# Beta added batch by batch inside the scan, and attention stacks sent by way of DRAM

## What was changed

The terms of the two stacks are reordered so that equal parts follow each other in runs of three, two and one. Each batch first stores its six parts in a DRAM buffer (q's parts in order, k's in reverse), waits for all six stores, and then loads each stack with three DMAs of 48, 32 and 16 rows. The wait for a free stack buffer (batch 3) moves behind the stores, and ScalarE, before it overwrites the parts, waits for the stores in place of the stack loads. Beta is added in four GpSimd instructions of four tiles each, after the drives of units 34, 42, 50 and 58 of the scan's 64; the one before the convolutions' end goes, with the waits for it.

```diff
--- before.py
+++ after.py
@@ -32,11 +32,12 @@
 HC = HID // P
 FAR = 1024.0
 
-Q_PART = (0, 0, 0, 1, 1, 2)
-K_PART = (0, 1, 2, 0, 1, 0)
+Q_PART = (0, 1, 2, 0, 1, 0)
+K_PART = (2, 1, 0, 1, 0, 0)
 NTERM = len(Q_PART)
 
-STACK_LOADS = 2 * NTERM
+RUNS = ((0, 3), (3, 2), (5, 1))
+STACK_LOADS = 2 * len(RUNS)
 ROW_CB = NTERM * HD
 ROW_MAX = ROW_CB + 3
 ROWS_A, ROWS_B = ROW_MAX, ROW_MAX + 3
@@ -336,6 +337,7 @@
         moe.close()
 
         key_d = dram("key_d", [EDGES], F16)
+        part_d = dram("part_d", [B, 2, 3, P, N], BF16)
 
         bc_d = dram("bc_d", [2 * DS, T])
         route_d = dram("route_d", [T, ROUTE])
@@ -353,6 +355,7 @@
         turned, xT_done = sem("turned"), sem("xT_done")
         qkv_full, v_read = sem("qkv_full"), sem("v_read")
         part_cast, part_rest, parts_done = sem("part_cast"), sem("part_rest"), sem("parts_done")
+        parts_out = [sem(f"parts_out{b}") for b in range(B)]
         stack_in = [sem(f"stack_in{b}") for b in range(B)]
         ones_in, row_in = sem("ones_in"), sem("row_in")
         cb_parts, cb_turned, cb_rows, cb_in = sem("cb_parts"), sem("cb_turned"), sem("cb_rows"), sem("cb_in")
@@ -410,18 +413,22 @@
 
         def load_stacks(queue, b):
 
-            if b >= 3:
-                queue.wait_ge(expo_full, (b - 2) * H * 2)
             for part in range(3):
                 if part < 2:
                     queue.wait_ge(part_cast, 2 * b + part + 1)
                 else:
                     queue.wait_ge(parts_done, b + 1)
-                for dst, side, parts in ((k_stack, 1, K_PART), (q_stack, 0, Q_PART)):
-                    for c in range(NTERM):
-                        if parts[c] == part:
-                            queue.dma_start(dst[c * HD:(c + 1) * HD, b % 3],
-                                            qk_part[:, b % 2, side, part, :]).then_inc(stack_in[b], 16)
+                queue.dma_start(part_d[b, 0, part], qk_part[:, b % 2, 0, part, :]).then_inc(parts_out[b], 16)
+                queue.dma_start(part_d[b, 1, 2 - part], qk_part[:, b % 2, 1, part, :]).then_inc(parts_out[b], 16)
+            queue.wait_ge(parts_out[b], 16 * 6)
+            if b >= 3:
+                queue.wait_ge(expo_full, (b - 2) * H * 2)
+            for dst, side, parts in ((k_stack, 1, K_PART), (q_stack, 0, Q_PART)):
+                for first, count in RUNS:
+                    row = 2 - parts[first] if side else parts[first]
+                    queue.dma_start(dst[first * HD:(first + count) * HD, b % 3],
+                                    part_d[b, side, row:row + count].rearrange("c (e h) n -> (c e) (h n)", e=HD)
+                                    ).then_inc(stack_in[b], 16)
 
 
         @block.sync
@@ -592,14 +599,16 @@
             pool.wait_ge(mamba_in, 16 * 12)
             pool.wait_ge(ln_done, 3 * B)
 
-            nc.gpsimd.tensor_tensor(h[:], h[:], beta_sb[:].rearrange("p (o d) -> p o d", o=1)
-                                    .to_broadcast([P, NT, D]), ALU.add).then_inc(beta_added, 1)
+            def add_beta(b):
+
+                hb = h[:, b * TB:(b + 1) * TB, :]
+                nc.gpsimd.tensor_tensor(hb, hb, beta_sb[:].rearrange("p (o d) -> p o d", o=1)
+                                        .to_broadcast([P, TB, D]), ALU.add).then_inc(beta_added, 1)
+
             for b in range(2):
 
                 cols, rest, mid = slice(b * N, (b + 1) * N), c_rest[:, b, :], c_mid[:, b, :]
                 pool.wait_ge(c_rest_done, b + 1)
-                if not b:
-                    pool.wait_ge(beta_added, 1)
                 if b:
                     pool.wait_ge(c_done, 2 * b)
                 nc.gpsimd.tensor_copy(mid[64:128], rest[64:128]).then_inc(c_mid_done, 1)
@@ -648,6 +657,8 @@
             pool.wait_ge(late_c_done, B - 2)
             for u in range(DS, SCAN_UNITS):
                 drive_and_read(u)
+                if u >= 2 * DS and u % 8 == 2:
+                    add_beta((u - 2 * DS) // 8)
             pool_read_of(POOL_READS - 1)
 
             for norm, b in LAST_NORMS:
@@ -724,7 +735,7 @@
                 link(nc.scalar.activation(qk[:, b % 2, 1, :], ps[:, QKV_BANK[b] + 1, :], ACT.Identity,
                                           bias=kb_sb[:]))
                 if b >= 2:
-                    act.wait_ge(stack_in[b - 2], 16 * STACK_LOADS)
+                    act.wait_ge(parts_out[b - 2], 16 * 6)
                 nc.scalar.copy(qk_part[:, b % 2, :, 0, :], qk[:, b % 2]).then_inc(part_cast, 1)
                 act.wait_ge(part_rest, b + 1)
                 nc.scalar.copy(qk_part[:, b % 2, :, 1, :], qk_rest[:]).then_inc(part_cast, 1)
@@ -1225,7 +1236,7 @@
                     link(nc.vector.tensor_tensor(xb, xb, gamma_sb[:].rearrange("p (o d) -> p o d", o=1)
                                                  .to_broadcast([P, TB, D]), ALU.mult))
                     if b == 0:
-                        dve.wait_ge(beta_added, 1)
+                        dve.wait_ge(beta_added, B)
                     link(nc.vector.tensor_tensor(hb, hb, xb, ALU.add))
                     norm_stats(b, h)
```

## The program it belongs to

```python
h = W_emb.T[tokens] + W_pos
a = layernorm(h)                                    # attention, 8 heads of 16
q, k, v = a @ q_w.T + q_b, a @ k_w.T + k_b, a @ v_w.T + v_b
scores = einsum("bnhd,bmhd->bhnm", q, k) / 4 + col_bias   # <- operands: the stacks
h = h + (softmax(scores) @ v) @ o_w.T + o_b
h = h + expert_of_sequence(layernorm(h))            # one of 16 experts for a sequence
x = layernorm(h)                                    # mamba block, 256 channels, 16 states
xi, z = split(x @ W_in)
xc = silu(causal_conv4(xi) + conv_b)
dt, Bm, Cm = projections(xc)
state = state * exp(dt * A) + (dt * xc) * Bm        # scan over 512 steps
y = (sum_over_states(state * Cm) + xc * D) * silu(z)
h = h + (layernorm(y @ W_out + x) * gamma + beta)   # <- beta
h = h + mixture_of_16_experts(layernorm(h)) + shared_mlp(layernorm(h))
```

## Baseline

| | us |
|---|---|
| median of 3 runs | 688.56 (688.4 to 690.85) |
| profiled execution, its own time | 690.71 |
| profiled execution, span | 688.9 |
| busy: PE / DVE / ACT / POOL | 456.9 / 495.3 / 274.1 / 318.5 |
| mean granted TensorE clock | 0.824 |

### Profiler output for the unedited kernel

The page is one execution under the profiler, slowest core; times in us unless marked ns, Lnnn a source line. Parts: engine busy times, 40 slices in busy tenths (PEclk is TensorE's granted clock), DMA queues, the critical chain, the costliest instruction groups (busy, mean ns, idle before and its releaser), DMA issues. The chain is left out here.

```text
span 688.9 us, 5874 instructions
## 1 busy us (share of the span) xinstructions
PE 456.9 (66%) x1772; PEld 223.0 (32%) x1772; DVE 495.3 (72%) x891; ACT 274.1 (40%) x424; POOL 318.5 (46%) x231
## 2 busy tenths in 40 slices
PE   0511669998988773966768667776778368737940
PEld 0300212233333533322223223232225346436930
DVE  2762687887833557969999999999995647784520
ACT  0211314663755161698443333444330633412520
POOL 5840000300000404149999679999862721105872
PEclk9955756999999676858999879999999559976995
DMA  6196422520000001165334247334103940021334
GB/s 203 35 116 72 70 23 73 69 28 1 2 1 1 16 0 15 41 113 110 104 96 117 87 126 204 100 107 118 47 0 136 379 103 0 0 62 40 45 37 72
DMA packets 38052, 51.13 MB, mean 74 GB/s; under 512 B 9592, under 2 KB 24193, under 8 KB 36737
## 3 DMA queue, kind: packets, MB, share of 16 engines
q1 hardware_dynamic: 32886, 44.18, 26.0%
q0 software_dynamic: 4432, 6.43, 6.2%
q10 hardware_dynamic: 705, 0.17, 0.2%
HBM read 39.71 MB, written 5.65 MB: 66 GB/s over the span
## 5 line engine op out<-in xcount | busy, mean ns | idle before, releaser
L1582 PE MATMUL ps<-read_out,id_f 128*128 128x512 f32 x256 | 136.4, 670 | 54.4 <-DVE read_out L1190 54.4
L620 POOL TENSOR_TENSOR drive<-dtx,b_row 128x1024 f32<-128x1024 f32 x64 | 148.8, 2355 | 12.0 <-DVE dtx L1156 9.7
L1179 DVE TENSOR_TENSOR_SCAN state<-ps,drive 128x1024 f32<-128x1024 f32 x64 | 144.5, 2277 | 1.5 <-ACT ps L849 1.5
L849 ACT ACTIVATE ps<-dt,a_neg 128x511 f32<-128x511 f32 x128 | 83.0, 681 | 113.6 <-DVE state L1179 113.5
L1086 DVE TENSOR_REDUCE nmax<-ps 128x1 f32<-128x512 f32 x128 | 82.8, 687 | 33.6 <-PE ps L1434 32.1
L1582 PEld LDWEIGHTS ps<-read_out,id_f 128*128 128x128 f32 x256 | 51.7, 211 | 130.1 <-DVE read_out L1190 77.6
L783 ACT ACTIVATE probs_mem<-ps 128x1024 f32<-128x1024 f32 x64 | 62.8, 1026 | 44.0 <-PE ps L1452 43.2
L1434 PE MATMUL ps<-k_stack,q_stack 99*128 99x512 bf16 x128 | 56.3, 451 | 25.4 <-DVE nmax L1086 13.1
L1190 DVE TENSOR_TENSOR read_out<-state,ps 128x1024 f32<-128x1024 f32 x49 | 58.4, 1194 | 0.0
L548 POOL TENSOR_SCALAR vare<-mv 128x4 f32<-128x4 f32 x20 | 4.9, 245 | 98.9 <-DVE mv L945 98.4
L631 POOL TENSOR_TENSOR read_out<-state,xi 128x1024 f32<-128x1024 f32 x15 | 35.3, 2356 | 18.6 <-DVE state L1179 16.5
(11 more groups left out here) (259 smaller groups left out, 798.9 us busy)
## 6 DMA issues: line engine op xcount, KB each, us to landing
b_row<-bc_d SPq DMA_DIRECT2D x32, 512.0 KB, 4.8
w_sb<-w SPq DMA_DIRECT2D x8, 1024.0 KB, 13.2
xi<-bc_d SPq DMA_DIRECT2D x15, 256.0 KB, 3.1
k_stack<-qk_part SPq DMA_DIRECT2D x18, 128.0 KB, 5.2
q_stack<-qk_part SPq DMA_DIRECT2D x18, 128.0 KB, 6.0
probs_mem<-key_d SPq DMA_DIRECT2D x4, 512.0 KB, 6.8
b_sb<-b SPq DMA_DIRECT2D x1, 1024.0 KB, 7.6
odd_d<-zero_sb SPq DMA_DIRECT2D x1, 1024.0 KB, 5.2
```

The costliest lines, as they stand in the source:

```text
L620: nc.gpsimd.tensor_tensor(drive[:, u % 4, :].rearrange("p (k n) -> p k n", n=N), dtx[:, :, b * N:(b + 1) * N], b_row[:, u // 2 % ROW_PAIRS ...
L849: ins = nc.scalar.activation(ps[:, 2 * (u % 2) + half, 1:], dt[:, half, b * N + 1:(b + 1) * N], ACT.Exp, scale=a_neg[:, half, n:n + 1])
L1179: nc.vector.tensor_tensor_scan(state[:, u % 4, :], ps[:, 2 * (u % 2):2 * (u % 2) + 2, :].rearrange("p k n -> p (k n)"), drive[:, u % 4, :] ...
L1582: ins = mm(ps[:, 4 + half, :], id_f[:], read_out[:, u % 4, half * N:(half + 1) * N], start=False, stop=True, skip_group_check=True)
```

## On the chip

The edit saved 0.83% of the run time.

The changed kernel takes 684.25 us (median of 5 runs, 681.09 to 686.96) where the kernel before takes 688.91 (688.4 to 690.85); the ratio is 0.9917, 95% interval 0.9892 to 0.9942. The profiled execution took 686.96 us, the longest of the five, with a span of 685.2 us.

A forecast was written before the change was run, and what follows sets the result against it. The prediction took the start of attention, held by late bias rows, as the bound. From 688.6 us it subtracted 4.5 for the earlier start and added 0.3, giving about 684.4 us, 80% between 680 and 689.5.

The forecast's parts named there:

- two terms: Start of attention: bias rows land 4 us earlier, the gather may give another; end: 4.5 us of that arrives whole.
- the bias rows land at 61 to 62 us: Before the first score matmul: column-bias rows, landing near 65.7 us before, were expected 4 us earlier.
- 4.5 us of it all reach the end: From the first score to the kernel's end: the earlier start was counted as 4.5 us off the total.
- may give another: Before attention: the edge gather that held the bias product 3.9 us might add to the 4 us from the bias rows.
- attention follows its first score: Attention onward: an earlier first score moves what follows, so 4.5 us was let reach the end.
- Packets: DMA queues, about 36 to 62 us: 1 KB packets at about 115 GB/s saturate the engines; the change halves such packets.
- The time of issue: SyncE's queue: waiting for six stores puts batch 1's loads at about 58 us, when the bias rows are mostly through.
- The round trip through DRAM: Stack loads: hidden, with batch 0's stack in by about 52 us and each later one needed long after.
- Beta: Convolution stage: about 4.1 us of VectorE freed, but ScalarE sets the stage, so no gain counted.
- the four adds: Scan stage: four GpSimd adds of about 1.16 us each, counted as 0 to 0.5 us lost.

## Afterwards

### Why the prediction was right, and which of its terms were not

**The cause.** All of the gain comes from the stacks: with them alone the kernel took 683.87 us (ratio 0.9897), with the beta half alone 690.0 (0.9996), with both 684.25 (0.9917). It is an earlier start of attention. The first score starts 7.8 us earlier, at 57.84 us instead of 65.68, because two small transfers no longer stand among bulk copies: the edge rows land in 2.7 us instead of 7.4, and the bias rows keep TensorE waiting for 7.3 us instead of 11.1. That the copies caused the second wait is shown by one run in which only batch 1's copies were held back until the bias rows were in: the wait fell to 6.3 us and the time to 685.15. For the first no run moved batch 0's copies alone; but in all four kernels that store six parts first the gathers landed in 2.7 or 2.8 us, and in the three with twelve copies in 6.9 to 7.4.

**The total, 684.4 us against 684.25, was right with two terms wrong in opposite directions, which is luck.** The prediction let the bias rows land at 61 to 62 us and let 4.5 us of it all reach the end. The start moved by 7.8 us. The edge rows, of which it said that they "may give another" microsecond, gave 4.0: it had counted the copies of both batches together, and had not seen that a batch's six stores leave the queues empty from about 36 to 38 us, while the edge rows are gathered. The shorter wait for the bias rows gave 3.8, near the 4 that it named. Against this, the 7.8 us at the first score are 5.0 at the first scan and 3.7 at the end of the profiled executions.

That attention follows its first score, as the prediction had it, is not what failed: with only batch 1's copies held back, a lead of 5.8 us at the first score was 6.2 at the first scan and 6.0 at the end. In the profile of the changed kernel the lead shrinks mainly where the granted TensorE clock was lower than before for the same work, for which the prediction had no term: by 0.7 us at the output projection of batch 1 (0.50 against 1.00, shown in the last section), by 0.9 at that of batch 3 (0.56 against 0.95 over 5 us), by 0.9 at a later input projection of the mamba block (0.50 against 0.71 over 5 us; its eight products took 5.77 us instead of 4.39), and by 1.2 in the scan stage, where VectorE waited 8.5 us for TensorE instead of 6.9 (0.82 against 0.89 in its first 35 us). Smaller losses, and 0.8 us won back after batch 3's projection, make up the rest. The profiled execution is the longest of five; the shortest, 681.09 us, had a mean clock of 0.842 against 0.821.

**Packets: the mechanism was partly wrong.** The prediction put the saturation down to packets of 1 KB, and the relief to reading in rows of 8 KB. With the loads broken into pieces of 1 KB again they moved 165 GB/s, with whole rows 175, and the time was 684.98 us. With 16 rows of the stack in every transfer, still in 8 KB rows from DRAM, the rate was 123 GB/s, where the copies from SBUF, 16 rows a time too, had 116. So the rates go with the rows that a transfer spans and not with the size of the packets. These transfers were also smaller, 128 KB each; but the stores, 128 KB each from 128 partitions, moved some 270 GB/s in their first burst, in the other direction. The Trainium skill's page "SBUF — State Buffer", section "Door 1: The DMA port swizzle", says that partitions 0 to 15 reach 4 of 16 ports and a transfer to them some 104 to 109 GB/s, and 0 to 31 or 0 to 63 reach 8 and 189 to 218. The rates here are near it, 116 and 123, a little above its figure, against 175 for the mix of 48, 32 and 16 rows; no run here measured a transfer of 48 rows by itself.

**The time of issue: right in kind.** Batch 1's loads were foreseen at 58 us, behind the bias rows, since SyncE waits for the six stores. They came at 54.15, just after the last of the bias rows' three DMAs had been issued (from 50.90, over 2.88 us), which is a narrow margin: with the stacks alone they came at 52.92, before the end of that issue, and the wait was 9.5 us instead of 7.3. The round trip through DRAM stayed hidden, as foreseen: no score waited for a stack.

**Beta: right.** VectorE was held for 4.1 us by GpSimd's add, yet the stage ends on ScalarE. With the beta half alone the step took 0.75 us instead of 4.88, VectorE waited 2.0 us more for ScalarE in each of two places, and the first scan started at 309.67 us, before at 309.84. In the scan the four adds of about 1.27 us cost no time: from the first scan to the last products it took 215.7 us with the beta half alone and 215.7 before, and by way of DRAM 215.5 with the adds (the loads in pieces of 1 KB) and 215.5 without. The 216.9 us of the changed kernel's own profile are thus not the adds'; they go with the longer waits for TensorE. The Trainium skill's page "SBUF — State Buffer", section "Who interferes with whom", says that a VectorE instruction with two SBUF inputs blocks while a GpSimd instruction that reads SBUF holds their shared port, and one with at most one SBUF input, outside VectorE's two-port modes, doesn't. The trace agrees: the step with two inputs in SBUF took 4.88 us beside the add, and the scans, whose decay is in PSUM, take 2277 ns in both kernels.

**What stays open.** How much of a lead at the first score becomes time is not settled. With 16 rows in every transfer the scores began 5.1 us earlier than before, and the median gained 1.1 us (687.87 against 689.02), though its one profile shows 3.0 us at the end; with the stacks alone they began 6.1 us earlier, and the median gained 5.5 (683.87 against 689.39). The wait for the bias rows differs by 0.9 us between these two (10.4 and 9.5), so most of the 4 us between their times comes from elsewhere. TensorE's clock may be part of it: over their ten executions each its mean was 0.819 to 0.828 with 16 rows and 0.821 to 0.842 with the stacks alone. The two ran on different chips, on both of which the kernel before had clocks of 0.82 to 0.84, and no pair of runs on one chip differs in the rows alone.

Nor was it tried whether the way through DRAM itself makes the low clock more frequent: of the seven kernels profiled, one execution each, the four with the stacks by way of DRAM all show it at the output projection of batch 1 (the eight products behind it take 1.94 us), and the three with the copies from SBUF don't (1.07).

### What to carry to other kernels

A small transfer that gates a stage should not share the queues with bulk copies that are needed later; look in the DMA view at what is moving while it is under way, and try first to hold the bulk back by a wait, which here took one line and gave 0.6%, without the way through DRAM. When a bulk copy has to spread rows over partitions, count the partitions that a transfer spans before the bytes of its pieces. A stalled engine is worth only what the engine that ends its stage allows: look for whom the stalled engine waits next.

### What was unexpected in the hardware

Pieces of 1 KB moved from DRAM nearly as fast as rows of 8 KB (165 and 175 GB/s), while loads with 16 partitions in every transfer, instead of 48, 32 and 16, moved 123.

TensorE's granted clock fell to half in the middle of uninterrupted work. Stretches of 1 us (length, busy us of PE, PEld, DVE, ACT and POOL with instructions, then the granted clock, DMA share, GB/s), first after the change and then before, each covering the end of the same output projection, of batch 1, and the eight products with the probabilities behind it:

```profile
184.00:185.00 1.00, 1.00 (x6) 0.70 (x5) 0.00 (x0) 0.00 (x0) 0.00 (x0) 0.69 0.00 0
185.00:186.00 1.00, 1.00 (x7) 0.32 (x10) 0.58 (x1) 0.00 (x0) 0.00 (x0) 0.50 0.00 0
186.00:187.00 1.00, 1.00 (x8) 0.00 (x0) 0.96 (x5) 0.00 (x0) 0.00 (x0) 0.50 0.00 0
```

```profile
191.00:192.00 1.00, 1.00 (x7) 0.64 (x6) 0.00 (x0) 0.00 (x0) 0.00 (x0) 1.00 0.00 0
192.00:193.00 1.00, 1.00 (x10) 0.16 (x8) 0.88 (x2) 0.00 (x0) 0.00 (x0) 1.00 0.00 0
193.00:194.00 1.00, 1.00 (x7) 0.21 (x3) 0.96 (x8) 0.00 (x0) 0.00 (x0) 1.00 0.00 0
```

And the eight products, in the timeline after and then before:

```profile
185.74 1.94 PE L1473 MATMUL ps<-probs_mem,v_aug 128*32 128x512 f32 x8
```

```profile
192.20 1.07 PE L1462 MATMUL ps<-probs_mem,v_aug 128*32 128x512 f32 x8
```

A clock of 0.50 is the lower level, 1.2 GHz, and 1.00 is 2.4 GHz. TensorE shows as busy without a gap in both, in the same order of small matmuls (128 columns each) before these products; in the one execution the clock fell there, in the other it didn't. What made it fall is not shown. So the same work can take a different time behind a change that doesn't touch it, and a gain read at the place of the change has to be read again at the end.
